# Router and expert stages of a vision tower: first and last pair dispatched by halves, router head reordered, rows scattered centred with their inverse root, first expert group of each pass split

## The diff under test

Five things change together.

- The rows of the second layer norm are scattered centred, not scaled. The inverse root goes with them in a column of its own (a row has one element more), and stage C applies it: as the scale of the silu, which becomes one activation for each tile in place of one for four, and within the weights of the picks, for the linear factor.
- The inverse root takes nine DVE operations in place of eleven (one step of another form and one Newton step in place of three). DVE waits for the buffer of rows before it writes the root.
- Before the first pair, the queries are computed with their own product and the pair no longer waits for the product of the query and the updated weights; the two heads of the pair's sum are put ahead.
- Pairs 0 and 7 are routed and scattered as two units of eight tiles each. The order on ScalarE and TensorE within a turn is new: in the middle pairs the first silu stands ahead of the squares; the cast of the high part follows the transposes.
- In each pass the first group goes through all steps as two halves of two tiles, and its first two tiles have a semaphore of their own for their loads.

```diff
     link(dve.tensor_scalar(y.bitcast(U32), y.bitcast(U32), -1.0, RSQRT_GUESS, ALU.mult, ALU.add))
-    for _ in range(3):
-        link(dve.scalar_tensor_tensor(t, y, -0.5, y, ALU.mult, ALU.mult))
-        link(dve.tensor_tensor(t, t, v, ALU.mult))
-        link(dve.scalar_tensor_tensor(y, t, 1.5, y, ALU.add, ALU.mult))
+    link(dve.tensor_tensor(t, y, y, ALU.mult))
+    link(dve.tensor_tensor(t, t, v, ALU.mult))
+    link(dve.scalar_tensor_tensor(t, t, -10.0 / 3.0, t, ALU.add, ALU.mult))
+    link(dve.scalar_tensor_tensor(y, t, 5.0, y, ALU.add, ALU.mult))
+    link(dve.scalar_tensor_tensor(t, y, -0.5 / ROOT_OF, y, ALU.mult, ALU.mult))
+    link(dve.tensor_tensor(t, t, v, ALU.mult))
+    link(dve.scalar_tensor_tensor(y, t, 1.5, y, ALU.add, ALU.mult))
     assert k[0] == ROOT_STEPS
...
+ROOT_STEPS = 9
+ROOT_OF = 64.0 / 9.0
...
-                with pool.Fori(0, PAIRS // 2, 1) as two_turns:
+                def send(r, ts):
+                    for t in ts:
+                        pool.indirect_dma_start(
+                            out=xs[0], out_offset=bass.IndirectOffsetOnAxis(ap=rows[r][:, t, SLOT:SLOT + 1].bitcast(U32), axis=0),
+                            in_=rows[r][:, t, :], in_offset=None).then_inc(sent[r], 16)
+
+                def pair(it, r):
+                    for c in range(2) if by_halves(it) else (1,):
+                        pool.wait_ge(s["ready"], unit_of(it, c) + 1)
+                        pool.wait_ge(s["kept"], it * 2 + (c + 1))
+                        pool.sem_inc(s["go"], 1)
+                        send(r, range(c * NT, (c + 1) * NT) if by_halves(it) else range(NT2))
+
+                pair(0, 0)
+                pair(1, 1)
+                with pool.Fori(1, PAIRS // 2 - 1, 1) as two_turns:
                     for r in range(2):
-                        pool.wait_ge(s["ready"], two_turns * 2 + (r + 1))
-                        pool.wait_ge(s["kept"], two_turns * 4 + (2 * r + 2))
-                        pool.sem_inc(s["go"], 1)
-                        for t in range(NT2):
-                            pool.indirect_dma_start(
-                                out=xs[0], out_offset=bass.IndirectOffsetOnAxis(ap=rows[r][:, t, SLOT:SLOT + 1].bitcast(U32), axis=0),
-                                in_=rows[r][:, t, :], in_offset=None).then_inc(sent[r], 16)
+                        pair(two_turns * 2 + r, r)
+                pair(PAIRS - 2, 0)
+                pair(PAIRS - 1, 1)
...
+                    if by_halves(it):
+                        next_token(0)
+                        square(0)
+                        transposed(0)
+                        high(0)
+                        keep(0)
+                        next_token(1)
+                        for c in range(2):
+                            next_first(c)
+                        for c in range(2):
+                            next_second(c)
+                        weights()
+                        difference(0)
+                        square(1)
+                        transposed(1)
+                        high(1)
+                        keep(1)
+                        difference(1)
...
+                    else:
+                        for c in range(2):
+                            next_token(c)
+                        for c in range(2):
+                            next_first(c)
+                        for c in range(2):
+                            square(c)
+                        for c in range(2):
+                            transposed(c)
+                        for c in range(2):
+                            high(c)
+                        for c in range(2):
+                            keep(c)
+                        for c in range(2):
+                            next_second(c)
+                        weights()
+                        difference(1)
...
-                dve.wait_ge(folded, 2)
-                dve.tensor_copy(nWq[:, :, :], ZB[1][:, 0:256].rearrange("p (l n) -> p l n", l=2)).then_inc(g_vec, 1)
...
-                            step("x2", c, dve.tensor_tensor(tiles(xt[:, c, :]), tiles(xt[:, c, :]), bc(half(rstd, c)), ALU.mult))
+                        inverse_root(dve, var_, std_, rs_, s["rstd"], unit * ROOT_STEPS)
+                        dve.wait_ge(free[r], two_turns + 1)
+                        step("root", 0, dve.tensor_copy(row[:, cols, ROOT], rs_))
+                        step("hroot", 0, dve.tensor_scalar(hr_, rs_, 0.5, None, ALU.mult))
...
-                        step("wt1", 0, dve.tensor_scalar(row[:, :, WT], th[:, :], 0.5, 0.5, ALU.mult, ALU.add))
-                        step("wt2", 0, dve.tensor_scalar(row[:, :, WT + 1], th[:, :], -0.5, 0.5, ALU.mult, ALU.add))
+                        step("wt1", 0, dve.scalar_tensor_tensor(row[:, cols, WT], th_, 1.0, hr_, ALU.add, ALU.mult))
+                        after("wt1")
+                        step("wt2", 0, dve.tensor_tensor(row[:, cols, WT + 1], rs_, row[:, cols, WT], ALU.subtract))
...
+                turn(0, 0, 0, (0,))
+                turn(0, 0, 0, (1,))
+                turn(1, 0, 1)
+                with dve.Fori(1, PAIRS // 2 - 1, 1) as two_turns:
                     for r in range(2):
                         turn(two_turns * 2 + r, two_turns, r)
-
-                dve.wait_ge(s["v"], K * PAIRS + 1)
+                turn(PAIRS - 2, PAIRS // 2 - 1, 0)
+                turn(PAIRS - 1, PAIRS // 2 - 1, 1, (0,))
+                turn(PAIRS - 1, PAIRS // 2 - 1, 1, (1,))
...
+                    if by_halves(it):
+                        t_x(0)
+                        logits(0)
+                        if more:
+                            for c in range(2):
+                                z_0(it + 1, c)
+                            for c in range(2):
+                                z_1x(c)
+                            for c in range(2):
+                                z_1s(it + 1, c)
+                            t_head(it + 1, 0, it)
+                        ranks(0)
+                        t_x(1)
+                        logits(1)
+                        if more:
+                            t_rest(it + 1, 0)
+                            t_head(it + 1, 1, it)
+                        ranks(1)
+                        if more:
+                            t_rest(it + 1, 1)
+                        return
+                    for c in range(2):
+                        z_0(it + 1, c)
+                    for c in range(2):
+                        t_x(c)
+                    for c in range(2):
+                        z_1x(c)
+                    for c in range(2):
+                        logits(c)
+                    for c in range(2):
+                        z_1s(it + 1, c)
+                    t_head(it + 1, 0, it)
+                    t_rest(it + 1, 0)
+                    t_head(it + 1, 1, it)
+                    ranks(1)
...
+                query(0)
+                query(1)
+                for c in range(2):
+                    t_head(0, c, None)
                 pe.wait_ge(g_vec, G_DONE)
+                first_z_0(0)
                 pe.wait_ge(wq_in, 1)
-                pe.matmul(ZB[1][:, 0:256], wqT[:, :], nW[:, :, :].rearrange("p l n -> p (l n)"), start=True, stop=True).then_inc(folded, 1)
-                pe.wait_ge(g_vec, G_DONE + 1)
-                for c in range(2):
-                    z_0(0, c)
-                for c in range(2):
-                    z_1x(c)
-                for c in range(2):
-                    z_1s(0, c)
+                first_z_1x(0)
+                first_z_0(1)
+                z_1s(0, 0)
+                first_z_1x(1)
+                z_1s(0, 1)
+                t_rest(0, 0)
+                pe.matmul(GB[:, 0:256], wqT[:, :], nW[:, :, :].rearrange("p l n -> p (l n)"), start=True, stop=True).then_inc(folded, 1)
+                t_rest(0, 1)
...
+def by_halves(it):
+    return isinstance(it, int) and it in (0, PAIRS - 1)
...
+                        early = isinstance(at.it, int) and at.n == 0 and t < HALF
+                        sp.dma_start(xt[at.j][:, t, :], xs[at.pick][bass.ds(row, 128), :]).then_inc(x_first if early else x_in[at.j], 16)
...
+                def silu(at, ts):
+                    k = at.j % 2
+                    for t in range(GT)[ts]:
+                        last = act.activation(gl[:, k, t * HID:(t + 1) * HID], HP[k][:, t, 0:HID], ACT.Silu,
+                                              scale=xt[at.j][:, t, ROOT:ROOT + 1])
+                    return last
...
+                    rows(0)
+                    hidden(0)
+                    rows(1)
+                    returned(0)
+                    hidden(1)
+                    result(0)
+                    second.loaded(pe)
+                    first.done(pe, "xT")
+                    turn_in(second, every)
+                    returned(1)
+                    into = weights(2, second)
+                    second.done(pe, "xT")
+                    second.back(2).done(pe, "hid")
```

(178 more changed lines are left out.)

297 lines of the change are left out of this document (150 added, 147 removed).

## What the kernel has to compute

```python
h = tok(x, W)                                  # patches, rfft, one projection: 16 x 1024 tokens of 64
n = layernorm(h)
keys, queries, values = n @ Wk, n @ Wq, n @ Wv
alr = sigmoid(n @ Wlr + blr) * 0.1
grads = grad(sum(alr * mean((lmm(Ws, bs, keys) - values) ** 2)))
nWs, nbs = adamw(Ws, bs, grads)                # one step
h = h + lmm(nWs, nbs, queries)                 # lmm: x = x + silu(x @ W[i] + b[i]), i = 0, 1
n = layernorm(h)                               # (h - mean) / sqrt(var + 1e-5)
p = softmax(n @ gate_w + gate_b)               # 16 experts
w, e = top_k(p, 2); w = w / sum(w)
h = h + sum_k w[k] * ((silu(n @ w1[e[k]]) * (n @ w2[e[k]])) @ w3[e[k]])
```

## The kernel as it stood

| | |
|---|---|
| time, median of 3 (lowest to highest) | 944.72 us (941.64 to 946.68) |
| profiled execution: time, span | 945.67 us, 943.8 us |
| busy: PE, DVE, ACT, POOL | 682.0, 450.9, 318.0, 417.6 us |
| scatters of stage B (L708), POOL | 128, 128.9 us busy |
| stores of pass 1 (L1189) and of pass 2 (L1193), POOL | 144 and 144, 141.1 and 141.3 us busy |
| mean granted TensorE clock | 0.879 |

### Profiler output for the unedited kernel

One profiled execution on the slowest core, in us unless ns is written; L12 is line 12 of the kernel. 1 busy time (PEld: TensorE's weight loads), 2 busy tenths in 40 slices (PEclk: granted clock), 3 DMA queues, 4 the chain that ended last, 5 costly groups with the idle time before them and its releaser, 6 DMA issues. The chain is left out here.

```text
span 943.8 us, 16000 instructions
## 1 busy us (share of the span) xinstructions
PE 682.0 (72%) x4421; PEld 456.0 (48%) x4422; DVE 450.9 (48%) x1033; ACT 318.0 (34%) x563; POOL 417.6 (44%) x435
## 2 busy tenths in 40 slices
PE   2789999999986787778771187778673686666750
PEld 2224434433443455555550176667572575665750
DVE  1155765666575288888886232223221132323220
ACT  0044436354534234444330043333331233333320
POOL 2000000000000007777777357777777277777774
PEclk9999999999997899888885598888977799999895
DMA  9996777967900752222212345555551433434320
GB/s 177 190 184 110 141 126 133 193 128 125 154 0 1 137 122 73 69 77 69 77 68 73 95 135 155 157 160 151 151 149 59 108 102 100 108 96 109 98 71 5
DMA packets 118114, 104.65 MB, mean 111 GB/s; under 512 B 27470, under 2 KB 111893, under 8 KB 118088
## 3 DMA queue, kind: packets, MB, share of 16 engines
q1 hardware_dynamic: 99400, 74.10, 38.9%
q0 software_dynamic: 17888, 30.06, 9.4%
q10 hardware_dynamic: 800, 0.16, 0.2%
HBM read 70.81 MB, written 35.58 MB: 113 GB/s over the span
## 5 line engine op out<-in xcount | busy, mean ns | idle before, releaser
L1189 POOL DMA_INDIRECT routed_rows<-cx x144 | 141.1, 980 | 62.0 <-issue 39.9
L708 POOL DMA_INDIRECT routed_rows<-rows x128 | 128.9, 1007 | 89.0 <-issue 79.9
L1193 POOL DMA_INDIRECT out_dram<-cx x144 | 141.3, 981 | 59.5 <-issue 41.8
L1291 PE MATMUL ct<-cst,cx 128*128 128x128 f32 x288 | 50.9, 303 | 124.0 <-DMA cx<-routed_rows 123.6
L695 POOL MEMSET nW<- 128x256 f32 x1 | 0.3, 312 | 305.7 <-POOLq L237 305.7
L443 PE MATMUL tok<-xb,M 128*64 128x512 f32 x512 | 123.5, 618 | 11.6 <-DMA xb<-in_x_dram 11.6
L1239 DVE TENSOR_TENSOR chid<-cgl,ch 128x512 f32<-128x512 f32 x72 | 49.5, 687 | 134.5 <-ACT cgl L1211 134.5
L1264 PE MATMUL cyp<-w3s,chT 128*128 x576 | 95.6, 317 | 9.8 <-issue 6.0
L1291 PEld LDWEIGHTS ct<-cst,cx 128*128 128x128 f32 x288 | 33.4, 151 | 136.8 <-DMA cx<-routed_rows 136.5
L1264 PEld LDWEIGHTS cyp<-w3s,chT 128*128 128x128 f32 x576 | 80.8, 217 | 24.8 <-issue 24.1
L1231 DVE TENSOR_TENSOR cwy<-cyp,cx 128x256 f32<-128x256 f32 x72 | 30.6, 425 | 130.3 <-PE cyp L1264 130.0
(11 more groups left out here) (206 smaller groups left out, 1133.1 us busy)
## 6 DMA issues: line engine op xcount, KB each, us to landing
cx<-routed_rows SPq DMA_DIRECT2D x288, 98.5 KB, 2.1
xb<-in_x_dram SPq DMA_DIRECT2D x32, 576.0 KB, 9.5
xb<-in_x_dram SPq DMA_DIRECT2D x32, 512.0 KB, 9.4
routed_rows<-pad SPq DMA_DIRECT2D x2, 1674.5 KB, 18.0
routed_rows<-cx POOLq DMA_INDIRECT x144, 2.5
out_dram<-cx POOLq DMA_INDIRECT x144, 2.2
xb<-in_x_dram SPq DMA_DIRECT2D x32, 64.0 KB, 9.4
w<-in_L_ffn_w_dram SPq DMA_DIRECT2D x4, 512.0 KB, 9.6
```

Of the source, the lines that this page charges most:

```text
L708: pool.indirect_dma_start(out=xs[0], out_offset=bass.IndirectOffsetOnAxis(ap=rows[r][:, t, SLOT:SLOT + 1].bitcast(U32), axis=0), in_=rows[ ...
L1189: pool.indirect_dma_start(out=xs[1], out_offset=bass.IndirectOffsetOnAxis(ap=xt[j][:, t, NEXT:NEXT + 1].bitcast(U32), axis=0), in_=xt[j][: ...
L1193: pool.indirect_dma_start(out=out_rows, out_offset=bass.IndirectOffsetOnAxis(ap=xt[j][:, t, ID:ID + 1].bitcast(U32), axis=0), in_=xt[j][:, ...
L1291: mm = pe.transpose(T1B[:, t * 128:(t + 1) * 128], xt[nxt.j][:, t, 0:2 * D], ident)
```

## Expected

Behind the first stage POOL's scatters were taken to set the end. From 944.7 us, 9 came off for the router stage and 6 for the two expert passes, giving about 930, range 924 to 937.

## Measured

New time over old: 0.9917, so faster.

The changed kernel takes 937.09 us (median of 6, 935.45 to 938.14) against 945.05 us for the kernel before in the same rounds: ratio 0.9917, 95% interval 0.9902 to 0.9932, so 8.0 us or 0.8% faster. That is the right direction, about half the 15 us forecast, and 0.1 us above the range (924 to 937).

What follows compares the result with a forecast made beforehand.

Steps and rivals of the forecast that it cites:

- First part of the sum, the head: Start of router stage: first pair's chain near 326 us, first scatter near 341, pair 1 about 374 against 376.
- the slow outcome: Router stage: logits no earlier and split pairs delay POOL at both ends; about 950 us, chance of slower 0.04.
- Second part, the middle pairs: Router's middle pairs: DVE period falls to about 20.7 us, under POOL's 20.9; scatters end near 520.5, 9 us counted.
- Third part, the passes: Expert passes: halved first group starts sends 4.5 us earlier, loses about 1.5 behind; net 3 a pass, 6 in all.
- The remark that four activations stay off the path: Silu in the expert passes: four activations in place of one stay off the path, no time counted for them.

## Review

### Why the prediction was right in direction and wrong in size

**Main cause of the outcome: the router's middle pairs got shorter, because ScalarE's new order brings the logits earlier and DVE has less to do.** The kernel became 8.0 us faster (945.05 to 937.09 us), and 7.1 us of the 7.5 between the profiles lie in the router stage, which shrank from 218.9 to 211.7 us. DVE's period, its time from one pair to the next, fell from 22.3 to 21.4 us. With only ScalarE's old order in the middle pairs put back it was 22.4 again, the stage took 218.7 us and the kernel 943.13. With only 1.3 us of work put back on DVE in each of six pairs it took 215.6 us and the kernel 941.10. The two don't add: without the order the shorter DVE work is worth nothing, since DVE then waits for the logits (1.9 to 3.2 us) and the squares (0.45); with it, it is worth about half its length.

**First part of the sum, the head: right in its times, but the halves lose, and the reason for the early start isn't shown.** The first and last pair are now routed as two half units each. The prediction said that the first pair's chain on DVE would start at 326 us, the first scatter at 341, the second half not before 353, and pair 1 at 374. Measured: 326.47, 341.00, 354.67, 374.17. Eight scatters do end before the second half is ready. But the sum took the halves as a small gain (pair 1 at 374 against 376) and put their loss only into the slow outcome. Two half units keep DVE for 27.3 us (326.47 to 353.78), where a whole pair takes some 21.4: an operation of the root takes 0.17 us on 128x8 and 0.18 on 128x16. With the first and last pair routed whole and all else as changed, pair 1's first scatter came at 369.96 instead of 374.17, the router stage took 207.7 us and the kernel 933.36. The halves cost 4.0 us. The other items of stage B, the earlier start (3.4 us: DVE began the first pair 14.7 us after POOL's first instruction of the stage, against 18.0) and the middle pairs, brought 11.2. That the query weights taken off the first pair's way brought the earlier start isn't shown. In the kernel before TensorE's granted clock fell to 0.50 there; with the new head it stayed at 1.00 in six of seven profiled kernels, which started after 14.7 to 14.9 us, and in the seventh it fell to 0.50 and the start came after 17.9, as late as before.

**Second part, the middle pairs: the mechanism held, the size was 2 us off.** The prediction counted on a DVE period of 20.7, under the 20.9 that POOL needs for a pair, and on 9 us in all from stage B. The period became 21.4, stage B gave 7.1, and the scatters ended at 523.5 instead of 520.5. The prediction took DVE's old wait for the logits from one pair, 0.53 us, but these waits alternated, 1.55, 0.62, 1.43, 0.53 and 1.38. TensorE's order in these pairs is as before; only ScalarE's changed. In the kernel after DVE still waited 1.2 to 3.0 us for the logits from pair 2 on, and how long followed TensorE's clock: the four matmuls just ahead of the logits took 2.39 us in the pair with a wait of 1.23, and 3.62 in the pair with a wait of 2.96, at granted clocks of 0.79 and 0.50. Lines of TensorE in the kernel after:

```profile
441.06 2.39 PE L1075 MATMUL bz<-bx,nWq 128*128 128x512 f32 x4
...
461.65 3.62 PE L1075 MATMUL bz<-bx,nWq 128*128 128x512 f32 x4
```

**Third part, the passes: the step that failed.** The prediction counted 3 us a pass for the split first group, 6 in all; all that follows the last scatter got 0.6 us shorter, which two executions can differ by. The first sends did come earlier, by 4.1 and 4.0 us against the 4.5 forecast. But it put what comes late behind them at 1.5 us, and POOL lost 3.4 and 4.0: a pass runs on without waiting only from the second group's sends, and in pass 1 these began 23.2 us after the last scatter where they had begun after 23.6. Before, POOL came to them straight from the first group's sends, and their rows had been ready since 20.7 us after the last scatter; now POOL waits for them, and they are ready only after 22.4. DVE's last step of the second group, in the kernel before and after (the last scatters ended at 530.44 and 523.52):

```profile
550.72 0.42 DVE L1233 TENSOR_TENSOR cx<-cx,cwy 128x256 f32<-128x256 f32 x1
```

```profile
545.48 0.43 DVE L1451 TENSOR_TENSOR cx<-cx,cwy 128x256 f32<-128x256 f32 x1
```

Both parts of the change hold the second group up: with the split and one activation its rows were ready after 21.5 us, with the group whole and four activations after 21.9. Its up-projection started 7.7 us after the first transpose (530.36 to 538.06), with the group whole and four activations 6.4 (534.70 to 541.09) and in the kernel before 6.0, since TensorE now goes through the first group in twice as many, shorter steps, with waits for ScalarE or DVE between them, before it comes to the second. With the group whole and all else as changed, the part behind the last scatter took 415.1 us instead of 412.8, and with one activation 412.2 instead of 410.8. So both splits together are worth 1.4 to 2.3 us, not 6.

**The remark that four activations stay off the path: wrong as well.** One activation of 128x512 takes 0.60 us, four of 128x128 take 1.14, on the chain up, silu, gate of every early group, and the gates on DVE wait for them:

```profile
543.25 1.14 ACT L1379 ACTIVATE cgl<-ch,cx 128x128 f32<-128x128 f32 x4 [0.60 <-PE ch L1519]
...
544.42 0.69 DVE L1455 TENSOR_TENSOR chid<-cgl,ch 128x512 f32<-128x512 f32 x1 [3.11 <-ACT cgl L1379]
```

With one activation, which leaves the inverse root out of the silu, the part behind the last scatter took 410.8 us instead of 412.8, and the kernel 934.00 instead of 937.09. These 2.0 us nearly cancel the split: with the group whole and one activation, so with neither, the kernel took 938.19 us, 1.1 more than with both. Further in, POOL paces the pass and the four cost nothing: in pass 1 from 560 to 720 us POOL's waits for DVE are 2.4 us in the kernel after and 3.3 in the kernel before. The Trainium skill (ScalarE: Activation LUTs, "What ACT_TABLE_LOAD costs") puts an activation at 186 ns plus 0.833 ns an element, about 93 ns more for a pointer operand such as the scale here, and an overlap of as much between neighbours. An estimate from it is 613 ns for the one and about 1,260 ns for the four; the trace, with 597 and 1,140 ns, is within 3% for the first and a tenth shorter for the second.

**What stays open.** The slower way out of the prediction (about 950, if the logits came no earlier and the halved pairs delayed POOL at both ends) didn't happen. Each of its conditions points at a real cost: with ScalarE's old order the kernel took 943.13 us, 2.6 under the kernel before's 945.70 in those rounds, and the halved pairs cost 4.0 us. How much of the early start belongs to the new head and how much to the clock is open. How the second group could keep its old distance behind a split first group was not tried, nor the whole pairs together with the other edits.

### What to carry to other kernels

Splitting the first unit of a pipeline pays only until the second unit is ready: put down when the second unit is ready, not only the first, and count the fixed cost of short operations on the engine that paces (here 27.3 us for two halves against some 21.4 for a whole). Work taken off an engine that waits further down its turn counts only once what it waits for comes earlier too; look at which operand ends that wait, and reorder for it. Read such a wait over several turns, since it can alternate (here 0.5 and 1.4 us). An operation cut in four can sit on the critical chain of the fill even where the steady pace hides it.

### What the runs showed of the hardware that was not expected

The clock of TensorE at the head of stage B differs between executions of the same code, and the start of the first pair with it. In the kernel before TensorE was busy 2.2 of 5 us there and the granted clock was 0.52; in the kernel after, the query product and the two heads filled the 5 us, and the clock stayed at 1.00. But the same stage B code in the run with the whole first group was granted 0.50, though TensorE was busy for 4.6 of the 5 us, and DVE began the first pair 17.9 us after POOL's first instruction of the stage instead of 14.7. So more work there doesn't by itself keep the clock up; whether it makes a fall rarer can't be told, with one profile of the kernel before. Windows of 5 us of the kernels before, after, and with the whole first group (busy us of PE, PEld, DVE, ACT, POOL, granted clock, DMA share, GB/s):

```profile
315.00:320.00 5.00, 2.23 (x3) 1.00 (x4) 2.79 (x10) 0.00 (x0) 0.00 (x0) 0.52 1.17 214
```

```profile
315.00:320.00 5.00, 5.00 (x25) 3.14 (x24) 2.54 (x10) 1.13 (x2) 0.00 (x0) 1.00 1.09 208
```

```profile
315.00:320.00 5.00, 4.62 (x8) 2.28 (x8) 3.86 (x16) 0.75 (x2) 0.00 (x0) 0.50 0.83 165
```

The two levels are 1.2 and 2.4 GHz. The Trainium skill (TensorE: Matmul & The Clock Gate, "Part 1: The HAM clock gate") says that how much of the same kernel runs at the lower level varies from run to run; these traces agree, with 3.2 us between two executions of the same head.
